# Another order of all engines' calls in the last fifth of a decoder layer

## What was changed

The lists of calls of TensorE, VectorE, ScalarE and GpSimd are put in another order from about tile 13's attention on, and one store stands ahead of one load on the DMA queue. The banks in `HOME` of products in that part are other ones. No function and no wait within a function is changed, and each engine makes the same calls. The core of the diff:

```diff
-    "att_back": "2165553615073161",
-    "ffn_gate": "3135771537616652",
-    "xat_values": "6764657031222315",
-    "moe_experts_0": "4765762352145340",
-    "moe_experts_1": "6230412652727353",
+    "att_back": "2165553615073141",
+    "ffn_gate": "3135771537616431",
+    "xat_values": "6764657031250303",
+    "moe_experts_0": "4765762352441533",
+    "moe_experts_1": "6230412652443454",
...
@@ GpSimd, the end
+            moe_ln_power(10)
+            moe_add(13)
             moe_ln_power(11)
-            moe_add(13)
             xat_ln_power(15)
             moe_add(14)
             moe_ln_power(12)
+            moe_add(15)
             moe_ln_power(13)
             moe_ln_power(14)
-            moe_add(15)
             moe_ln_power(15)
...
@@ TensorE, the end
             xat_values(15)
             moe_logits(14)
-            moe_experts(14, 0)
             moe_experts(13, 1)
             moe_experts(14, 1)
+            moe_experts(14, 0)
             moe_turn(15)
             moe_logits(15)
+            moe_experts(15, 0)
             moe_experts(15, 1)
-            moe_experts(15, 0)
...
@@ VectorE, the first part
             moe_mix(8)
+            moe_sum(8)
             moe_mix(9)
             ffn_silu(11)
             ffn_product(11)
+            moe_stats(8)
+            att_reciprocal(13)
             xat_out(10)
             ffn_silu(12)
+            att_divide(13)
+            xat_stats(10)
             moe_layernorm(7)
-            xat_stats(10)
-            att_reciprocal(13)
-            moe_sum(8)
-            att_divide(13)
+            moe_moments(8)
+            xat_moments(10)
+            ffn_product(12)
             moe_sum(9)
-            xat_moments(10)
-            moe_stats(8)
-            moe_moments(8)
-            ffn_product(12)
             moe_stats(9)
...
@@ VectorE, the end
             moe_choose(14)
+            moe_stats(12)
             xat_out(15)
+            xat_stats(15)
             moe_weights(14)
-            xat_stats(15)
-            moe_layernorm(11)
             xat_moments(15)
             moe_mix(13)
-            moe_stats(12)
             xat_layernorm(15)
+            moe_moments(12)
+            moe_layernorm(11)
             moe_sum(13)
-            moe_moments(12)
+            moe_top(15)
+            moe_choose(15)
+            moe_weights(15)
+            moe_layernorm(12)
+            moe_mix(14)
             moe_stats(13)
-            moe_mix(14)
-            moe_top(15)
-            moe_layernorm(12)
-            moe_choose(15)
+            moe_sum(14)
             moe_moments(13)
-            moe_weights(15)
-            moe_sum(14)
             moe_stats(14)
-            moe_moments(14)
+            moe_mix(15)
             moe_layernorm(13)
-            moe_layernorm(14)
-            moe_mix(15)
             moe_sum(15)
             moe_stats(15)
+            moe_moments(14)
             moe_moments(15)
+            moe_layernorm(14)
             moe_layernorm(15)
```

More of the change, by code:

```diff
@@ L52 @@
     "probs": "1253375302654215141224305043056252132667606715514420064630475353",
-    "att_values": "7115176432677644",
-    "att_back": "2165553615073161",
-    "att_turn": "7556512500323114",
-    "att_project": "2150451511303176",
-    "ffn_turn": "2311103401270355",
-    "ffn_gate": "3135771537616652",
[L59 to L63, removed]
-    "xat_values": "6764657031222315",
-    "moe_turn": "7031353722563024",
-    "moe_logits": "1046370767550127",
-    "moe_experts_0": "4765762352145340",
-    "moe_experts_1": "6230412652727353",
+    "att_values": "7115176432677641",
+    "att_back": "2165553615073141",
+    "att_turn": "7556512500323140",
+    "att_project": "2150451511303131",
+    "ffn_turn": "2311103401270415",
+    "ffn_gate": "3135771537616431",
+    "ffn_up": "2751004754337355",
+    "ffn_down": "0456041034423105",
+    "xat_turn": "4766266562752415",
+    "xat_scores": "2701531432052035",
+    "xat_turn_probs": "6211666161350303",
+    "xat_values": "6764657031250303",
+    "moe_turn": "7031353722210004",
+    "moe_logits": "1046370767203004",
+    "moe_experts_0": "4765762352441533",
+    "moe_experts_1": "6230412652443454",
 }
@@ L415, in _ @@
             max_stack(14)
+            store(6)
             max_stack(15)
-            store(6)
             store(7)
@@ L721, in _ @@
             ffn_power(12)
+            ffn_residual(12)
             moe_add(9)
@@ L725, in _ @@
             keep_causal(14, 0)
-            ffn_residual(12)
             moe_ln_power(7)
             keep_causal(14, 1)
+            moe_ln_power(8)
+            keep_causal(15, 0)
             xat_ln_power(10)
-            keep_causal(15, 0)
-            moe_ln_power(8)
             keep_causal(15, 1)
@@ L735, in _ @@
             ffn_ln_power(12)
+            ffn_power(14)
             ffn_residual(13)
             xat_residual(11)
-            ffn_power(14)
             ffn_residual(14)
+            xat_residual(12)
             moe_ln_power(9)
-            xat_residual(12)
             ffn_power(15)
@@ L747, in _ @@
             xat_ln_power(12)
+            ffn_ln_power(14)
             xat_residual(13)
-            ffn_ln_power(14)
             xat_residual(14)
@@ L754, in _ @@
             moe_add(12)
-            moe_ln_power(10)
             xat_residual(15)
             xat_ln_power(14)
+            moe_ln_power(10)
+            moe_add(13)
             moe_ln_power(11)
-            moe_add(13)
             xat_ln_power(15)
@@ L1491, in _ @@
             moe_logits(9)
+            scores_turned(13, 3)
             max_turn(14)
-            scores_turned(13, 3)
             scores(15, 0)
@@ L1510, in _ @@
             ffn_gate(11)
+            ffn_turn(12)
             scores_turned(14, 3)
             max_turn(15)
-            ffn_turn(12)
             ffn_up(11)
@@ L1516, in _ @@
             xat_values(10)
+            att_back(13)
             ffn_up(12)
+            v_project(15)
             scores_turned(15, 0)
-            att_back(13)
-            v_project(15)
             scores_turned(15, 1)
@@ L1523, in _ @@
             scores_turned(15, 2)
+            scores_turned(15, 3)
             att_turn(13)
+            att_back(14)
             ffn_down(11)
-            scores_turned(15, 3)
-            att_back(14)
             att_project(13)
@@ L1532, in _ @@
             att_values(15)
+            moe_logits(10)
             ffn_turn(13)
             att_project(14)
-            moe_logits(10)
             xat_turn(11)
             ffn_gate(13)
+            xat_turn(12)
             xat_scores(11)
             att_back(15)
-            xat_turn(12)
             ffn_up(13)
+            ffn_turn(14)
             xat_scores(12)
+            xat_turn_probs(11)
             att_turn(15)
-            xat_turn_probs(11)
-            ffn_turn(14)
             moe_experts(10, 0)
             att_project(15)
+            xat_turn_probs(12)
             xat_values(11)
-            xat_turn_probs(12)
             ffn_gate(14)
@@ L1562, in _ @@
             moe_turn(12)
+            moe_experts(11, 0)
             xat_scores(13)
-            moe_experts(11, 0)
+            xat_turn(14)
             moe_logits(12)
             ffn_down(15)
-            xat_turn(14)
             xat_turn_probs(13)
-            xat_scores(14)
             xat_values(13)
             moe_experts(12, 0)
+            xat_scores(14)
             moe_experts(11, 1)
+            moe_experts(12, 1)
             xat_turn(15)
@@ L1576, in _ @@
             xat_scores(15)
-            moe_experts(12, 1)
             moe_turn(13)
@@ L2200, in _ @@
             exponentials(14, 0)
+            ffn_normalize(12)
             ffn_copy(11)
-            ffn_normalize(12)
             xat_exp(10)
@@ L2212, in _ @@
             ffn_tanh(12)
-            v_copy(15)
             exponentials(15, 0)
@@ L2216, in _ @@
             att_copy_values(14)
+            v_copy(15)
+            exponentials(15, 2)
             att_copy(13)
-            exponentials(15, 2)
             exponentials(15, 3)
@@ L2229, in _ @@
             ffn_tanh(13)
+            ffn_normalize(14)
             xat_copy(12)
             xat_exp(11)
-            ffn_normalize(14)
+            xat_copy_probs(11)
             att_copy(15)
             ffn_copy(14)
-            xat_copy_probs(11)
             xat_exp(12)
             moe_exp(10)
+            ffn_squares(15)
             xat_copy_probs(12)
-            ffn_squares(15)
             ffn_tanh(14)
@@ L2245, in _ @@
             ffn_tanh(15)
+            xat_copy(13)
             moe_copy_logits(11)
-            xat_copy(13)
             moe_copy(12)
+            moe_copy_logits(12)
             moe_exp(11)
-            moe_copy_logits(12)
             xat_exp(13)
@@ L2257, in _ @@
             moe_scale(12)
+            xat_copy(15)
             xat_copy_probs(14)
-            xat_copy(15)
             moe_copy(13)
+            xat_exp(15)
             moe_copy_logits(13)
-            xat_exp(15)
```

(80 more changed lines are left out.)

## The program it belongs to

```python
x = x + min_gru(rmsnorm(x, w_rms_mix), Wg, bg, Wv, bv, Wd, bd)
x = x + sliding_attn(rmsnorm(x, w_rms_attn), Wqkv, Wo)      # 16 heads of 8, causal within 128 rows
x = x + glu_ffn(rmsnorm(x, w_rms_ffn), Wgate, Wup, Wout)    # 128 -> 512 -> 128
...
x = _layernorm(x + _L0_attn_ref(x, ...), axis=-1)           # the three lines above are _L0_attn_ref
x = _layernorm(x + _L0_xattn_ref(x, ctx_1024, ctx_1024, mask_SxS2_fk0, ...), axis=-1)
x = _layernorm(x + _L0_ffn_ref(x, L0_ffn_Wr, L0_ffn_Wi, L0_ffn_Wo), axis=-1)  # 8 experts, the best 2 count
```

## The kernel as it stood

| what | value |
| --- | --- |
| time, median of 3 (lowest to highest) | 226.09 us (225.13 to 226.34) |
| the profiled execution: its time, its span | 226.2 us, 224.2 us |
| TensorE (PE) busy | 207.9 us, 93% of the span |
| VectorE (DVE) busy | 184.0 us, 82% |
| ScalarE (ACT) busy | 172.2 us, 77% |
| GpSimd (POOL) busy | 140.7 us, 63% |
| chain that ended last: PE, DVE, ACT | 57%, 16%, 9% of the span |

### One profiled run, no edit

How to read it: one execution, slowest core, us unless ns; L and a number is a source line. 1 busy time by engine, 2 the same in 40 slices (tenths; PEclk the granted TensorE clock), 3 DMA queues, 4 the chain that set the end, 5 groups by cost and what they waited for, 6 DMA issues and landing times.

```text
span 224.2 us, 6948 instructions
## 1 busy us (share of the span) xinstructions
PE 207.9 (93%) x2170; PEld 173.5 (77%) x2170; DVE 184.0 (82%) x667; ACT 172.2 (77%) x663; POOL 140.7 (63%) x302
## 2 busy tenths in 40 slices
PE   7889999999999999999999999999998999998840
PEld 3569988998988799799778988798795898874310
DVE  3673775479879799987998999989997897999984
ACT  4799987986898796889699889986677867646730
POOL 5454545637568765777468766974648847548452
PEclk9999999999999999999999999999999999999997
DMA  4998645575732424002300464434560000000001
GB/s 101 258 263 196 175 112 127 142 163 115 178 110 52 105 55 108 0 7 49 108 1 16 107 165 107 121 99 107 139 151 7 6 24 15 16 0 1 12 24 35
DMA packets 33715, 20.05 MB, mean 89 GB/s; under 512 B 20496, under 2 KB 31248, under 8 KB 33680
## 3 DMA queue, kind: packets, MB, share of 16 engines
q1 hardware_dynamic: 32992, 19.35, 34.6%
q10 hardware_dynamic: 688, 0.26, 0.4%
HBM read 14.16 MB, written 5.24 MB: 87 GB/s over the span
## 4 chain that ended last, share of the span: by engine, by line
PE 57%; DVE 16%; ACT 9%; issue 7%; DMA 5%; SPq 4%; POOL 2%; POOLq 0%; DVEq 0%; ACTq 0%
PE ps L966 8%; PE ps L931 5%; PE ps L843 5%; PE ps L1048 5%; PE ps L898 4%; PE ps L920 4%; PE ps L989 4%; DMA k_stack<-qk_scratch 3%; PE ps L877 3%; PE ps L857 3%; PE ps L900 2%; DVE acc L2488 2%; PE ps L780 2%; PE ps L1029 2%; SPq L343 2%
## 5 line engine op out<-in xcount | busy, mean ns | idle before, releaser
L2373 DVE TENSOR_REDUCE neg_max<-ps 128x4 f32<-128x512 f32 x64 | 43.1, 677 | 4.9 <-PE ps L900 4.6
L1707 ACT ACTIVATE probs<-ps 128x512 f32<-128x512 f32 x64 | 38.5, 607 | 4.2 <-PE ps L920 3.9
L464 POOL TENSOR_TENSOR lrs<-mv,neghalf 128x1 f32<-128x1 f32 x48 | 26.6, 555 | 23.9 <-DVE mv L2418 8.4
L464 POOL TENSOR_TENSOR rs<-ss,neghalf 128x1 f32<-128x1 f32 x48 | 27.2, 569 | 21.3 <-ACT junk L1626 21.0
L966 PE MATMUL ps<-xT,guT 128*128 128x128 f32 x256 | 34.0, 276 | 0.0
L1048 PE MATMUL ps<-w_moe,y2T 128*128 128x512 f32 x64 | 32.6, 599 | 0.4 <-ACT terms L1786 0.4
L966 PEld LDWEIGHTS ps<-xT,guT 128*128 128x128 f32 x256 | 31.2, 192 | 0.3
L524 POOL TENSOR_SCALAR_AFFINE_SELECT probs<-probs 128x600 f32<-128x600 f32 x32 | 24.3, 760 | 7.5 <-ACT probs L1707 7.2
L898 PE MATMUL ps<-k_stack,q_stack 125*128 125x128 bf16 x256 | 24.9, 219 | 1.2 <-DMA k_stack<-qk_scratch 1.0
L920 PE MATMUL ps<-q_stack,k_stack 128*128 128x128 bf16 x256 | 24.8, 219 | 0.0
L920 PEld LDWEIGHTS ps<-q_stack,k_stack 128*128 128x128 bf16 x256 | 18.9, 99 | 3.8 <-issue 2.3
(11 more groups left out here) (156 smaller groups left out, 585.5 us busy)
## 6 DMA issues: line engine op xcount, KB each, us to landing
q_stack<-qk_scratch SPq DMA_DIRECT2D x48, 96.0 KB
k_stack<-qk_scratch SPq DMA_DIRECT2D x48, 96.0 KB
qk_scratch<-qk_parts SPq DMA_DIRECT2D x16, 192.0 KB, 2.7
ctx_sb<-in_ctx_dram SPq DMA_DIRECT2D x4, 256.0 KB, 3.7
qk_scratch<-qk_parts SPq DMA_DIRECT2D x16, 64.0 KB, 2.6
out_dram<-x_all SPq DMA_DIRECT2D x16, 64.0 KB, 1.6
x_all<-in_x_dram SPq DMA_DIRECT2D x2, 256.0 KB, 3.1
raw<-in_L_ffn_Wi_dram SPq DMA_DIRECT2D x1, 512.0 KB, 5.4
```

The source lines that it names most:

```text
L464: nc.gpsimd.tensor_tensor(dst, src, neghalf[:], ALU.pow).then_inc(S[rsd], 1)
L1707: nc.scalar.activation(probs[:, b, n, :, :], view("probs", 4 * k + n), ACT.Exp, scale=HD ** -0.5).then_inc(S["att_p"], 1)
L2373: nc.vector.tensor_reduce(neg_max[:, b, QUARTER * n:QUARTER * n + QUARTER], view("scores", 4 * k + n), AX_X, ALU.max, negate=True).then_in ...
```

## Measured

Slower: a run takes 1.5% more time than it did.

The changed kernel took 228.81 us (median of 4; 228.56 to 231.99), the kernel before 226.22 us beside it: a ratio of 1.0146, 95% interval 1.0099 to 1.0194. It is slower, outside the forecast range. The profiled execution's span grew from 224.2 to 226.6 us. The granted clock was 1.00 in both executions until TensorE's last product had ended, so the clock has no part in the difference of the two.

What follows compares the result with a forecast made beforehand. It took TensorE as the bound from 180 and VectorE from 200 on. Its terms, -0.5 - 0.35 - 0.3 + 0.35 + 0.2 + 0.35 = -0.25 us, gave 225.8 us, range 224.2 to 227.2 us.

Steps and rivals of the forecast that it cites:

- VectorE is the bound from 200 on, so time comes only from its idle time: From 200 on VectorE bounds (4.72 of 5 us from 205); gains only from its filled idle time or reordered end-chain links.
- 0.5 us of idle VectorE time from 180 is filled, by sums and statistics of the experts of tiles 8 and 9: Ten microseconds from 180: a third of VectorE's 1.67 us idle filled by MoE tiles 8 and 9, winning 0.5 us.
- One LayerNorm of 0.35 us less ahead of the last cross-attention LayerNorm: Tile 11's LayerNorm moves behind the last cross-attention LayerNorm, leaving 0.35 us less in its way.
- Mix 14 taken from between ends nothing sooner: Between last cross-attention LayerNorm and last router maximum: removing mix 14 opens a gap but ends nothing sooner.
- 0.3 us won at the last pair sum, as the power of tile 14 no longer stands ahead of it: Last pair sum (217.59): tile 14's power, 0.56 us, no longer ahead of it; 0.2 to 0.4 us won.
- 0.9 us given back at the end: End chain: LayerNorm 13 costs 0.35 us, moments 14 about 0.2 us, power 14 about 0.35 us, each ahead of a last step.
- close reuse of banks stalls TensorE, 227.3 us: Strongest slower way: two or three bank readers behind VectorE's queue stall TensorE 0.5 us each, ending at 227.3 us; slower overall 0.21.

## Afterwards

### Why the prediction was wrong

The forecast was 225.8 us, a little under the kernel before (226.22 us beside the changed kernel), with a range up to 227.2 us; the changed kernel took 228.81 us, a ratio of 1.0146.

*The main cause.* With the new order and the new banks TensorE comes later to the cross-attention of the last two tiles. The scores of tile 15 end 2.18 us later after a common mark, the end of the feed-forward up product of tile 11 (29.26 against 27.08 us). The values of tile 14, just ahead of them on TensorE, are as late, and VectorE stands 0.84 us for these. The last LayerNorm ends 2.42 us later after the mark. Three things make up the 2.18 us, and one comes behind them.

- Two calls stand in worse places: the scores and mask of tile 14 behind the values and output of tile 13, and an expert product of tile 12 (0.86 us) ahead of the turn of tile 15. Made alone in the kernel before, these moves cost 0.96 us at the scores of tile 15 and 0.79 us at the end. Undone together in the changed kernel they gave 0.87 and 0.78 us back. With the scores and mask of tile 14 alone put back, the scores of tile 15 gained 0.06 us, and 0.09 us with the expert product alone put back (and one GpSimd call that by itself gave nothing), since each waits for what the other holds.
- Banks reused closely: with the changed order kept and every product put in the bank that was freed longest ago, 0.77 us came back at the scores of tile 15 and 0.86 us at the end, half of it ahead of the up product of tile 15. On top of the two calls put back, these banks gave 0.63 us at the scores.
- About 0.7 us (27.76 against 27.08 us) is still there at the scores of tile 15 with all of this undone, 0.47 us of it already at the end of the up product of tile 15 (20.77 us after the mark, 20.30 us before). Up to there it grows in steps of at most 0.15 us, by short waits; which call makes them was not tried and stays open.
- From the start of the last cross-attention LayerNorm to the start of the last LayerNorm of all 0.31 us more passed (8.81 instead of 8.50 us), where the order of the end is new. The kernel before with the two moves alone keeps the old order there and loses nothing in this part; no run put that order back in the changed kernel.

The Trainium skill, "TensorE: Matmul & The Clock Gate", section "Step-by-step: what each phase is for", says that products stay in program order and only weight loads are pulled ahead. The trace agrees: the input of tile 15's turn was there at 205.18 and its weight load ran at 205.69, but the turn waited behind expert products until 206.12.

*Step by step.*

- "VectorE is the bound from 200 on, so time comes only from its idle time": this is the step that failed. High busy time (4.72 of 5 us) showed a full engine, not one that could not be starved. In the changed kernel it was busy 4.03 of 5 us there and stood 0.84 us for one product. What TensorE's own new order costs was no term of the sum at all.
- "0.5 us of idle VectorE time from 180 is filled, by sums and statistics of the experts of tiles 8 and 9": its busy time there fell from 8.33 to 7.41 us. These calls stood in that stretch in the kernel before already (from 181.22 on). In the changed kernel the sum and statistics of tile 8 ran ahead of it (176.83 and 179.79), and calls behind them waited, 0.91 us of it for one power on GpSimd.
- "One LayerNorm of 0.35 us less ahead of the last cross-attention LayerNorm": right by itself. From the cross-attention output of tile 15 to that LayerNorm 2.22 us passed instead of 2.58. But that output came later by more than this, and the LayerNorm 2.11 us later (213.39 to 215.50), as the chain to it goes through TensorE.
- "Mix 14 taken from between ends nothing sooner": the last router maximum starts 1.77 us after that LayerNorm instead of 1.88, about as said.
- "0.3 us won at the last pair sum, as the power of tile 14 no longer stands ahead of it": the size was right (it starts 5.20 us after that LayerNorm instead of 5.54), the reason was not, so this was luck. In the kernel before the expert terms that the pairs are summed from ended at 217.99 and the first sum began at 218.12, so the power (to 218.14) held it by 0.13 us at most, and in the changed kernel, with no power there, it still began 0.08 us behind its terms. The 0.30 us come from VectorE: the expert weights of tile 15 were there 2.74 us after the end of that LayerNorm instead of 3.04, since the last LayerNorm of tile 12 and the moments of tile 13 no longer stand among their steps.
- "0.9 us given back at the end" (LayerNorm 13, moments 14, power 14): right in kind, too large. From the pair sum to the last LayerNorm 3.61 us passed instead of 2.96, so 0.65 us. LayerNorm 13 delayed the last sum by 0.18 us instead of 0.35, moments 14 by nothing instead of 0.2 (statistics to moments of tile 15 take 0.23 us in both kernels), and power 14 cost 0.38 us.
- The slower side, "close reuse of banks stalls TensorE, 227.3 us": a real part, 0.86 us, and less than half. That TensorE's own order could put work ahead of the last tile was not considered, though both moves stand in the full diff.

### What to carry to other kernels

When the order of calls is changed, follow the last item's chain through every engine's list and count what now stands ahead of each of its steps, on the engine that runs its list in order; busy shares don't show that. Where two calls each hold up the same later one, undoing one shows nothing: undo both, or make both alone in the kernel before. A bank that a product takes over ties it to the reader of the product before, so give it the one freed longest ago.

### What the runs showed of the hardware that was not expected

- What the calls take repeats closely: with TensorE's order and banks the same up to there, the up product of tile 15 ended 21.20, 21.20, 21.21, 21.21 and 21.23 us after the mark in five kernels, while the mark itself moved by up to 0.9 us. So 0.1 us can be read from one trace, where the time of the whole program needs a third of a per cent.
- The granted clock of TensorE fell to 0.50, its 1.2 GHz level, for about 3 us in two executions while products were still to come: from 209.4 on with the scores and mask of tile 14 put back, and from 214.7 on with both calls and the banks put back. In the first, an expert product of two passes then took 2.00 us instead of the 1.10 us of the changed kernel, and the end came 1.1 us later than there, more than either the two calls or the banks gave back. TensorE had been busy for 1.01 of the 2 us from 207 on in that execution. It was busy for the same 1.01 us there in the changed kernel, whose clock stayed at 1.00, so these runs do not show what makes it fall.
